# A two-layer decoder on eight cores: the place of a projection between score matmuls, and the engine that copies transposed attention

## The chip, the cores and the metric

The kernel runs on the 8 cores of one Trainium2 chip, four cores on each of two dies. Every core computes 2 of the 16 sequences and nothing is exchanged between cores. The metric is the device time of the slowest core, in microseconds (us). TensorE multiplies matrices into PSUM; VectorE, ScalarE and GpSimd work on tiles; SyncE issues the DMAs. In the rows TensorE is PE (its weight loads PEld), VectorE DVE, ScalarE ACT, GpSimd POOL.

## What is computed

The reference is two decoder layers over x of shape (16, 128, 256), each with an attention, a second mixing step and a feed-forward step, with a residual and a layer norm after each step. The change touches the first of the six steps alone, a differential attention with 16 query heads on 4 key heads:

```python
q = (x @ Wq).reshape(B, T, H, 2 * DH).transpose(0, 2, 1, 3)   # H = 16, DH = 16
k = (x @ Wk).reshape(B, T, KV, 2 * DH).transpose(0, 2, 1, 3)  # KV = 4
q1, q2 = _rope(q[..., :DH]), _rope(q[..., DH:])               # k1, k2 likewise
a1 = softmax(q1 @ k1.T * scale + mask)
a2 = softmax(q2 @ k2.T * scale + mask)
out = (a1 - lam * a2) @ v
```

After it come a group norm, the output projection, the residual and the layer norm; then a long convolution, a mixture of experts, a second attention, a recurrence and a second feed-forward step.

## The kernel before

The first attention of a core is 8 units: unit k is sequence b = k // 4 with query row group j = k % 4, and holds 4 key heads with 2 maps of 128 by 128 each, so 8 maps. Every engine has one instruction stream, written out by hand in `program`, and semaphores order the streams against each other.

TensorE, unit k, in this order:

- `pe_scores` (L467): two mask matmuls (L477, 128 rows of the array, bf16, 512 columns) put the causal mask into two PSUM banks; then four score matmuls (L485), each on 32 rows of the array, in two pairs. The two of a pair go to different banks and different rows. Each of the second pair waits (semaphore `scored`) until the one of the first pair in its own bank is done. From unit 2 on, the masks wait for the exponentials of unit k - 2, which read the same banks.
- `project` (L333, matmuls at L342) of one item: four f32 matmuls of 128 by 128, which the trace shows as 8 records, since each f32 matmul is two. There are 10 items, for each sequence one of keys and four of queries; items 0 to 2 come ahead of unit 0, the others by the table `items = {0: [3], 1: [4], 2: [5, 6], 3: [7], 4: [8], 5: [9]}`. So unit 2 has two items, one behind the other, x16 in the trace. In unit 6 `project_values` (L351) stands in that place. A projection waits for its weights (`w_in`), its part of x (`x_in`), and the rotation of the item two before it (`roped`), which frees its PSUM bank; the values wait for the last rotation.
- `pe` (L488): from unit 3 on, four transposes (L497) of the difference map of unit k - 3, into one of two banks in turn.

VectorE, turn k, in this order: the maxima of unit k's 8 maps (`dve_max`, L424); the rotation and sum of the turn's items (`rotate`, L278, `add`, L285), in turn 6 the copy of the values (L318); the reciprocals of unit k - 1's sums (L444); the copy of the transposed difference of unit k - 4 out of PSUM (`dve_turn`, L428), for units 0 to 4; the factors of unit k - 1 (L454); the difference of unit k - 2's two maps (L464). In turn 0 the lambdas come between: two products ahead of the first maxima (L303, L305), and the signs behind them (L310 to L313).

ScalarE, unit k: 8 exponentials with their sums (`act`, L417), which wait for the maxima. After the last unit it copies the transposed differences of units 5, 6 and 7 (`act_turn`, the same L428) between other work. GpSimd multiplies unit k - 1's maps by their factors (L407).

After unit 7 TensorE goes on with convolution matmuls (L706, L707), the values of each sequence (L504), the remaining transposes and the output projection.

A transposed difference goes through `dT_ps[u % 2]`; the semaphore `dT_done` counts the copies. The transposes of unit u wait for `dT_done` at u - 1, and the values of the first sequence for 4.

Of the kernel before, what the change touches and what calls it, by code (L numbers as in the profile page):

```python
# [26 lines left out]
REP0 = H0 // KV0  # L27
# [39 lines left out]
def tokens(b):  # L67

    return slice(b * T, (b + 1) * T)
# [294 lines left out]
def heads0(nc, m, env, p0):  # L364
# [5 lines left out]
    N = B * REP0  # L370
    R = ROWS0
    VW = 2 * DH0
    DVE_TURNS = REP0 + 1
    PLACES = (0, 2, 1, 3)
    env["heads_from"] = m.taken
    negmax = m.sb("a0_negmax", [P, 2, R])
# [18 lines left out]
    dT_done = m.sem("a0_dT_done")  # L395
# [31 lines left out]
    def turn(copy, u):  # L427
        return copy(diffT[:, u // REP0, :, u % REP0, :], dT_ps[u % 2][:, :].rearrange("p (k t) -> p k t", k=KV0))  # L428

    def dve_turn(dve, k):  # L430
        if 0 <= k - 4 < DVE_TURNS:
            dve.wait_ge(turned, k - 3)
            turn(nc.vector.tensor_copy, k - 4).then_inc(dT_done, 1)

    def act_turn(act, u):
# [28 lines left out]
            nc.vector.tensor_tensor(diff[:, u % 2, :, :], pair[:, :, 0, :], pair[:, :, 1, :], ALU.add)\  # L464
                .then_inc(diff_done, 1)

    def pe_scores(pe, k):  # L467
        b, j = divmod(k, REP0)
        if k == 0:
            pe.wait_ge(env["const"], 6)  # L470
        pe.wait_ge(p0["kz_done"], b + 1)
        pe.wait_ge(p0["added"], b * p0["rows"] + j + 2)
        banks = [s_all[k % 2][:, h * BANK:(h + 1) * BANK] for h in range(2)]
        for h in range(2):
            if k >= 2:
                pe.wait_ge(exped, R * (k - 2) + R // 2 * (h + 1))
            nc.tensor.matmul(banks[h], ident_b[:, :], causal[:, :, :].rearrange("p a s -> p (a s)"),  # L477
                             start=True, stop=False)
        for at, place in enumerate((0, 2, 1, 3)):

            kv, h, i = PLACES[place], place // 2, place % 2
            c = slice(kv * VW, (kv + 1) * VW)
            if at >= 2:
                pe.wait_ge(scored, KV0 * k + at - 1)
            nc.tensor.matmul(banks[h][:, i * 2 * T:(i + 1) * 2 * T], Q[c, b, j, :],  # L485
                             kz[c, b, :, :].rearrange("p r s -> p (r s)"), start=False, stop=(at >= 2)).then_inc(scored, 1)
# [13 lines left out]
    def pe_values(pe, b):  # L500
        pe.wait_ge(p0["v_done"], 1)
        pe.wait_ge(dT_done, REP0 * b + REP0)
        for place, kv in enumerate(PLACES):
            last = nc.tensor.matmul(oT_ps[b][kv * VW:(kv + 1) * VW, :], V[:, b, kv * VW:(kv + 1) * VW],  # L504
                                    diffT[:, b, place, :, :].rearrange("p j t -> p (j t)"), start=True, stop=True)
        last.then_inc(pv_done, 1)

    return dict(units=N, act=act, dve_max=dve_max, dve=dve, pool=pool, pe_scores=pe_scores, pe=pe,
                pe_values=pe_values, act_turn=act_turn,
                oT_ps=oT_ps, pv_done=pv_done, exped=exped, rows=R)  # L510
# [1307 lines left out]
def program(nc, inp, out):  # L1818

    with ExitStack() as whole:  # L1820
# [28 lines left out]
        with ExitStack() as layer0:  # L1849
# [18 lines left out]
            pr = projections0(nc, m0, env, inp)  # L1868
            h0 = heads0(nc, m0, env, pr)
# [10 lines left out]
        def halves_of(b):  # L1880
            return env["XTh"][:, :, tokens(b)]
# [4 lines left out]
        def keep_clock(n):  # L1886


            for _ in range(n):
                nc.tensor.matmul(banks[2][:, 0:P], env["ones"][:, :], env["ones"][:, :], start=True, stop=True)  # L1890
# [98 lines left out]
        @block.scalar  # L1989
        def _(act):  # L1990
            pr["act"](act)
            for k in range(h0["units"]):
                h0["act"](act, k)
            cv["act_store"](act, 0)
            h0["act_turn"](act, 5)
            cv["act_store"](act, 1)
            mo["w_high"](act, 0)
            h0["act_turn"](act, 6)
            cv["act_store"](act, 2)
            h0["act_turn"](act, 7)  # L2000
            cv["act_store"](act, 3)
            o0["act_normalise"](act, 0)
            cv["act_store"](act, 4)
            mo["w_high"](act, 1)
            o0["act_normalise"](act, 1)
            cv["act_store"](act, 5)
            cv["act_store"](act, 6)
            ln["act"](act, LN_ATTN0, 0, env["XTf"][:, :, tokens(0)])
            cv["act_store"](act, 7)
            ln["act"](act, LN_ATTN0, 1, env["XTf"][:, :, tokens(1)])  # L2010
            mo["act_router"](act)
            mo["w_high"](act, 2)
            for b in range(B):
                ln["act"](act, LN_CONV0, b, halves_of(b))
            mo["act_power"](act)
            for u in range(mo["steps"]):
                mo["act"](act, u)
                if u - 2 in a1_early:
                    a1["w_high"](act, a1_early[u - 2])
            k1["act_prepare"](act)  # L2020
            for b in range(B):
                ln["act"](act, LN_MOE0, b, halves_of(b))
            f1["act_weights"](act)
            a1["project_read"](act, 0)
            a1["project_read"](act, 1)
            for k in range(a1["steps"]):
                a1["act"](act, k)
            a1["act_last"](act)
            for b in range(B):
                ln["act"](act, LN_ATTN1, b, env["XTk"][:, :, b, 1:T + 1])  # L2030
            k1["act"](act)
            for b in range(B):
                ln["act"](act, LN_WKV1, b, halves_of(b))
            f1["act"](act)
# [64 lines left out]
        @block.tensor  # L2099
        def _(pe):  # L2100
            def convolve(first, end):
                for h in range(first, end):
                    cv["pe_convolve"](pe, h)

            pe.wait_ge(env["ones_set"], 1)
            keep_clock(6)
            for i in range(pr["early"]):
                pr["project"](pe, i)
            for k in range(h0["units"]):
                h0["pe_scores"](pe, k)  # L2110
                for i in pr["items"].get(k, []):
                    pr["project"](pe, i)
                if k == 6:
                    pr["project_values"](pe)
                h0["pe"](pe, k)
            convolve(0, 2)
            h0["pe_values"](pe, 0)
            h0["pe"](pe, 8)
            convolve(2, 6)
            h0["pe"](pe, 9)  # L2120
            o0["pe_average"](pe, 0)
            h0["pe"](pe, 10)
            convolve(6, 8)
            h0["pe_values"](pe, 1)
            convolve(8, 11)
            o0["pe_average"](pe, 1)
            o0["pe_multiply"](pe, 0)
            convolve(11, 14)
            o0["pe_multiply"](pe, 1)
            ln["pe"](pe, LN_ATTN0, 0)  # L2130
            convolve(14, HC)
            ln["pe"](pe, LN_ATTN0, 1)
            keep_clock(2)
            for b in range(B):
                cv["pe_residual"](pe, b)
            for b in range(B):
                for lb in range(LB):
                    cv["pe_sum"](pe, b, lb)
            keep_clock(7)
            for b in range(B):  # L2140
                ln["pe"](pe, LN_CONV0, b)
            keep_clock(3)
            mo["pe"](pe)
            keep_clock(8)
            for b in range(B):
                ln["pe"](pe, LN_MOE0, b)
            keep_clock(3)
            a1["pe_first"](pe)
            for k in range(a1["steps"]):
                a1["pe"](pe, k)  # L2150
            a1["pe_last"](pe)
            keep_clock(5)
            for b in range(B):
                ln["pe"](pe, LN_ATTN1, b)

            keep_clock(6)
            for ct in range(DT):
                k1["pe_new_exponents"](pe, ct)
                k1["pe_out_exponents"](pe, ct)
            k1["pe_denominator_first"](pe, 0)  # L2160
            k1["pe_denominator"](pe, 0)
            k1["pe_numerator"](pe, 0)
            k1["pe_denominator_first"](pe, 1)
            k1["pe_denominator"](pe, 1)
            k1["pe_residual"](pe)
            k1["pe_turn"](pe, 0)
            k1["pe_numerator"](pe, 1)
            keep_clock(3)
            k1["pe_turn"](pe, 1)
            f1["pe_bias"](pe)  # L2170
            keep_clock(5)
            f1["pe_turn_normalised"](pe)
            keep_clock(1)
            f1["pe"](pe)
# [85 lines left out]
```

## Time and profile before

| | |
|---|---|
| median of the two runs | 220.15 us (219.28 to 221.02) |
| the profiled execution | 219.55 us |
| span of its slowest core, core 7 | 217.8 us |
| spans of the eight cores | 211.5 to 217.8 us |
| busy on core 7: PE, DVE, ACT, POOL | 200.9, 158.4, 110.6, 113.4 us |
| granted TensorE clock of core 7, mean | 0.953 |

The spans run from a core's first to its last instruction; the profiled execution's own time is 1.75 us above the longest. A clock of 1.00 is TensorE's full clock of 2.4 GHz, and 0.50 its half, 1.2 GHz. Times in the rows are from the start of the core's span. "x8" is the number of records merged into a row; what stands in square brackets is the idle time of the engine ahead of the row and what ended it.

### The profile page before, as it was taken

How to read it: one execution, taken by the hardware profiler on the slowest of the kernel's cores; microseconds unless marked ns; L12 is line 12 of the kernel's file. 1: busy time of each engine (PE TensorE's matmuls, PEld its weight loads, DVE VectorE, ACT ScalarE, POOL GpSimd, SP SyncE). 2: the span in 40 equal slices, each digit the busy share in tenths (PEclk: the TensorE clock that was granted, in tenths of full speed). 3: DMA queues.
4: the chain of work that ended last, by engine and by line, in shares of the span. 5: the costliest groups of instructions: out<-in, count | busy, mean ns of one | idle time of the engine just before them, and what ended most of it. 6: DMA issues, size and time to landing. Idle time of an engine off the chain costs nothing.

```text
span 217.8 us, 4183 instructions; the slowest of 8 cores (211.5 to 217.8 us)
## 1 busy us (share of the span) xinstructions
PE 200.9 (92%) x1384; PEld 175.7 (81%) x1384; DVE 158.4 (73%) x382; ACT 110.6 (51%) x367; POOL 113.4 (52%) x123
## 2 busy tenths in 40 slices
PE   7499999998998999999999999999889999889991
PEld 6455576746787989999998998999889999767790
DVE  0278468979438446696867789987989977679864
ACT  2005557897754035426260677778667856237020
POOL 3086316775664244945952266875767693127102
PEclk9855579999999999999999999999999999999999
DMA  4772899000087990182660255698689300000001
GB/s 113 201 212 48 189 225 398 11 0 0 9 323 141 291 357 26 47 309 85 198 236 0 31 186 165 182 258 301 188 251 320 108 2 5 0 0 3 0 0 48
DMA packets 19703, 29.77 MB, mean 137 GB/s; under 512 B 3009, under 2 KB 9314, under 8 KB 19682
## 3 DMA queue, kind: packets, MB, share of 16 engines
q1 hardware_dynamic: 19682, 29.51, 44.8%
q8 instruction: 11, 0.18, 0.3%
q14 instruction: 10, 0.08, 0.2%
HBM read 29.21 MB, written 0.29 MB: 135 GB/s over the span
## 4 chain that ended last, share of the span: by engine, by line
PE 65%; DVE 12%; DMA 10%; POOL 5%; issue 5%; SPq 2%; ACT 1%; POOLq 0%; DVEq 0%
PE scores L92 15%; PE scores L485 7%; DMA a_wv_raw<-in_a_wv 6%; PE bank L342 6%; PE bank L991 5%; PE bank L738 3%; DMA p_w<-in_a_w 3%; PE bank L1388 3%; PE scores L1890 2%; PE scores L81 2%; PE scores L477 2%; PE scores L706 2%; PE scores L628 2%; PE scores L991 2%; DVE X L148 2%
## 5 line engine op out<-in xcount | busy, mean ns | idle before, releaser
L417 ACT ACTIVATE a_probs<-scores,a_negmax 128x128 f32<-128x128 f32 x64 | 22.5, 379 | 10.2 <-DVE a_negmax L424 10.2
L407 POOL TENSOR_TENSOR a_scaled<-a_probs,a_factor 128x1024 f32<-128x1024 f32 x8 | 17.5, 2182 | 14.7 <-DVE a_factor L454 14.7
L1150 POOL TENSOR_TENSOR a_w_lo<-a_w_full,a_w_hi 128x512 fp32r<-128x512 f32 x16 | 21.1, 1319 | 5.7 <-ACT a_w_hi L1140 5.7
L188 POOL TENSOR_TENSOR ln_rstd<-ln_var_eps,minus_half 128x1 f32<-128x1 f32 x12 | 7.0, 585 | 31.1 <-DVE ln_var_eps L136 31.1
L834 POOL TENSOR_TENSOR m_w_lo<-m_w_raw,m_w_hi 128x1024 fp32r<-128x1024 f32 x8 | 19.0, 2378 | 7.0 <-ACT m_w_hi L826 6.6
L1222 POOL TENSOR_TENSOR a_normed<-a_probs,a_recip 128x256 f32<-128x256 f32 x16 | 11.4, 711 | 19.5 <-DVE a_recip L1283 19.5
L342 PEld LDWEIGHTS bank<-p_xT,p_w 128*128 128x128 f32 x80 | 14.5, 273 | 6.9 <-DMA p_w<-in_a_w 4.0
L1243 ACT ACTIVATE a_probs<-scores,a_negmax 128x128 f32<-128x128 f32 x32 | 11.5, 364 | 16.1 <-DVE a_negmax L1272 16.1
L342 PE MATMUL bank<-p_xT,p_w 128*128 128x128 f32 x80 | 16.6, 376 | 3.3 <-DMA p_w<-in_a_w 2.8
L1125 DVE TENSOR_TENSOR a_w_full<-a_w_raw 128x512 f32<-128x512 f32 x16 | 16.1, 1003 | 1.2 <-DMA a_w_raw<-in_a_w 1.2
L1890 PE MATMUL scores<-ones 128*128 128x128 f32 x98 | 14.3, 295 | 1.1 <-DVE ones L2038 1.1
L485 PE MATMUL scores<-p_kz,p_Q 32*128 32x256 f32 x64 | 14.6, 532 | 0.4
L1158 POOL TENSOR_TENSOR a_wv_lo<-a_wv_full,a_wv_hi 128x256 fp32r<-128x256 f32 x16 | 14.5, 903 | 0.0
L1890 PEld LDWEIGHTS scores<-ones 128*128 128x128 f32 x98 | 13.2, 208 | 1.5 <-DVE ones L2038 1.1
L875 ACT ACTIVATE m_act_g<-scores 128x256 f32<-128x256 f32 x16 | 6.1, 384 | 15.8 <-PE scores L92 15.5
L200 ACT ACTIVATE XTh<-bank 128x256 fp32r<-128x256 f32 x6 | 2.3, 384 | 23.4 <-PE bank L194 23.2
L92 PE MATMUL scores<-XTh,a_w_hi 128*128 128x256 f32 x64 | 14.1, 301 | 0.0
L417 ACT ACTIVATION_READ_ACCUMULATOR a_probs<-scores,a_negmax 128x1 f32 x64 | 13.9, 218 | 0.0
L485 PEld LDWEIGHTS scores<-p_kz,p_Q 32*128 32x128 f32 x64 | 6.3, 229 | 9.2 <-issue 4.7
L92 PE MATMUL scores<-XTh,m_w_hi 128*128 128x256 f32 x64 | 13.7, 296 | 0.0
L278 DVE TENSOR_TENSOR p_rot<-bank,p_trig 128x256 f32<-128x256 f32 x10 | 4.2, 419 | 12.1 <-DMA p_row_mask<-in_row_mask 8.6
L1182 DVE TENSOR_TENSOR a_o_lo<-a_o_full,a_o_hi 128x256 fp32r<-128x256 f32 x16 | 12.9, 807 | 0.0
(262 smaller groups left out, 636.4 us busy)
## 6 DMA issues: line engine op xcount, KB each, us to landing
a_w_raw<-in_a_w SPq DMA_DIRECT2D x16, 512.0 KB, 6.0
m_w_raw<-in_m_w SPq DMA_DIRECT2D x8, 512.0 KB, 5.1
a_wv_raw<-in_a_wv SPq DMA_DIRECT2D x8, 512.0 KB, 6.7
a_o_raw<-in_a_wo SPq DMA_DIRECT2D x16, 256.0 KB, 4.5
c_toep<-c_rows_dram SPq DMA_DIRECT2D x1, 2048.0 KB, 14.3
m_w_down<-in_m_down SPq DMA_DIRECT2D x8, 256.0 KB, 3.7
p_w<-in_a_w SPq DMA_DIRECT2D x5, 256.0 KB, 6.5
n_wo<-in_a_wo SPq DMA_DIRECT2D x1, 512.0 KB, 5.3
```

The source lines that it names most:

```text
L92: last = nc.tensor.matmul(out, weights[i](n), x[k](n), start=(i == k == n == 0), stop=(k == 1 and n == tiles - 1))
L342: last = nc.tensor.matmul(proj_ps[i % 2][:, half * T:(half + 1) * T], w[:, dt, c], xT[:, dt, tokens(b)], start=(dt == 0), stop=(dt == DT - 1))
L407: nc.gpsimd.tensor_tensor(scaled[:, u % 2, :, :], probs[:, u % 3, :, :], factor[:, u % 2, :].unsqueeze(2).broadcast_to([P, R, T]), ALU.mult)\
L417: nc.scalar.activation(probs[:, k % 3, r, :], s_all[k % 2][:, r * T:(r + 1) * T], ACT.Exp, bias=negmax[:, k % 2, r:r + 1], accum_out=sums[ ...
L485: nc.tensor.matmul(banks[h][:, i * 2 * T:(i + 1) * 2 * T], Q[c, b, j, :], kz[c, b, :, :].rearrange("p r s -> p (r s)"), start=False, stop= ...
L834: nc.gpsimd.tensor_tensor(w_lo[:, e % RING, :, :], w_raw[:, e % RAW, :, :], w_hi[:, e % RING, :, :].bitcast(F32), ALU.subtract).then_inc(w ...
L991: last = nc.tensor.matmul(out_ps[e % 2][b][:, 0:D], hid[:, e % HRING, ht, tokens(b)], w_down[:, e % DOWN, ht, :], start=(ht == 0), stop=(h ...
L1125: nc.vector.tensor_tensor(w_full[:, h % 2, :, :], w_raw[:, h % RAW, :, 0, :], w_raw[:, h % RAW, :, 1, :], ALU.mult)\
L1150: nc.gpsimd.tensor_tensor(w_lo[:, h % RING, :, :], w_full[:, h % 2, :, :], w_hi[:, h % RING, :, :].bitcast(F32), ALU.subtract).then_inc(wl ...
L1158: nc.gpsimd.tensor_tensor(wv_lo[:, c % 2, dt, :], wv_full[:, dt, :], wv_hi[:, c % 2, dt, :].bitcast(F32), ALU.subtract).then_inc(wvlo_done, 1)
L1182: nc.vector.tensor_tensor(o_lo[:, h % RING, :], o_full[:, h % 2, :], o_hi[:, h % RING, :].bitcast(F32), ALU.subtract).then_inc(olo_done, 1)
L1890: nc.tensor.matmul(banks[2][:, 0:P], env["ones"][:, :], env["ones"][:, :], start=True, stop=True)
```

## The change

- In `pe_scores` the projection of the unit (the first item of the table's list, or the values in unit 6) is called between the first and the second pair of score matmuls. In unit 2 the second item stays behind the second pair. Unit 7 has no projection, and nothing changes in it.
- VectorE copies the transposed differences of units 0, 2 and 4 only. ScalarE copies those of units 1 and 3, behind the exponentials of unit 4 and of unit 6.
- Since copies of the two engines now alternate, VectorE's copies of units 2 and 4 wait for `dT_done` at 2 and at 4.

```diff
-    DVE_TURNS = REP0 + 1
+    DVE_TURNS = (0, 2, 4)
...
     def dve_turn(dve, k):
-        if 0 <= k - 4 < DVE_TURNS:
+        if k - 4 in DVE_TURNS:
             dve.wait_ge(turned, k - 3)
+            if k > 4:
+                dve.wait_ge(dT_done, k - 4)
             turn(nc.vector.tensor_copy, k - 4).then_inc(dT_done, 1)
...
-    def pe_scores(pe, k):
+    def pe_scores(pe, k, between):
...
         for at, place in enumerate((0, 2, 1, 3)):
 
+            if at == 2:
+                between(k)
...
             for k in range(h0["units"]):
                 h0["act"](act, k)
+                if k in (4, 6):
+                    h0["act_turn"](act, k - 3)
...
+            def project_of(k):
+                if k in pr["items"]:
+                    pr["project"](pe, pr["items"][k][0])
+                if k == 6:
+                    pr["project_values"](pe)
+
...
             for k in range(h0["units"]):
-                h0["pe_scores"](pe, k)
-                for i in pr["items"].get(k, []):
+                h0["pe_scores"](pe, k, project_of)
+                for i in pr["items"].get(k, [])[1:]:
                     pr["project"](pe, i)
-                if k == 6:
-                    pr["project_values"](pe)
                 h0["pe"](pe, k)
```

## Rows read from the trace of the kernel before

**Rows 1.** Spans and mean granted clock by core.
```profile
core 1: 216.5 us, clock 0.992
...
core 7: 217.8 us, clock 0.953
```

**Rows 2.** Chain of waits, core 7: start us, us, what.
```profile
40.29 0.43 PE scores L477 x2
40.72 0.68 PE scores L485 x4
41.40 0.74 PE scores L485 x4
...
45.55 0.86 DVE a_negmax L424
```

**Rows 3.** Windows, core 7: busy by engine, then PEclk, DMA share, GB/s.
```profile
12.26:17.58 5.32, 5.27 (x20) 3.00 (x19) 5.01 (x7) 0.56 (x3) 5.32 (x4) 0.50 0.70 186
...
22.90:29.92 7.02, 6.97 (x27) 4.70 (x26) 2.93 (x7) 4.61 (x27) 1.90 (x1) 0.50 0.89 200
30.53:33.38 2.85, 2.80 (x22) 2.05 (x22) 2.78 (x8) 0.14 (x3) 1.73 (x1) 1.00 0.91 256
```

**Rows 4.** Timeline of PE, core 7.
```profile
10.39 2.07 PE L342 MATMUL bank<-p_xT,p_w 128*128 128x128 f32 x8 [2.00 <-DMA p_w<-in_a_w]
```

**Rows 5.** Core 4: timeline of PE, then two windows with columns as in rows 3.
```profile
19.41 0.59 PE L477 MATMUL scores<-causal,ident_b 128*128 128x512 bf16 x2 [3.00 <-DVE p_Q L285]
...
22.23 3.78 PE L342 MATMUL bank<-p_xT,p_w 128*128 128x128 f32 x16
...
24.00:25.00 1.00, 1.00 (x7) 1.00 (x7) 0.62 (x2) 1.00 (x8) 0.00 (x0) 0.50 1.11 201
27.60:28.20 0.60, 0.59 (x4) 0.34 (x4) 0.45 (x1) 0.00 (x0) 0.60 (x1) 1.00 1.02 410
```

**Rows 6.** Core 0: timeline of PE, then a window with columns as in rows 3.
```profile
14.44 1.58 PE L342 MATMUL bank<-p_xT,p_w 128*128 128x128 f32 x8 [1.79 <-DMA p_w<-in_a_w]
...
19.27 2.07 PE L342 MATMUL bank<-p_xT,p_w 128*128 128x128 f32 x8
...
20.50:22.50 2.00, 2.00 (x10) 1.02 (x9) 1.09 (x5) 1.86 (x11) 0.28 (x2) 0.67 1.02 338
```

**Rows 7.** Timeline of weight loads, core 7: half clock, then one whole unit at full clock.
```profile
19.84 0.54 PEld L485 LDWEIGHTS scores<-p_kz,p_Q 32*128 32x128 f32 x4 [0.77 <-PE scores L485]
21.03 1.78 PEld L342 LDWEIGHTS bank<-p_xT,p_w 128*128 128x128 f32 x8 [0.65 <-issue]
...
37.28 0.30 PEld L485 LDWEIGHTS scores<-p_kz,p_Q 32*128 32x128 f32 x4 [0.42 <-issue]
38.03 0.34 PEld L485 LDWEIGHTS scores<-p_kz,p_Q 32*128 32x128 f32 x4 [0.45 <-PE scores L485]
38.69 0.97 PEld L342 LDWEIGHTS bank<-p_xT,p_w 128*128 128x128 f32 x8 [0.33 <-issue]
39.58 0.47 PEld L497 LDWEIGHTS bank<-ident,a_diff 128*128 128x128 f32 x4
40.02 0.21 PEld L477 LDWEIGHTS scores<-causal,ident_b 128*128 128x128 bf16 x2
```

**Rows 8.** Timelines of DVE and ACT, core 7.
```profile
38.80 1.22 DVE L424 TENSOR_REDUCE a_negmax<-scores 128x8 f32<-128x1024 f32 x1 [0.15 <-PE scores L485]
39.95 0.41 DVE L278 TENSOR_TENSOR p_rot<-bank,p_trig 128x256 f32<-128x256 f32 x1
...
40.06 0.37 ACT L417 ACTIVATE a_probs<-scores,a_negmax 128x128 f32<-128x128 f32 x1 [0.47 <-DVE a_negmax L424]
...
42.73 0.24 ACT L417 ACTIVATION_READ_ACCUMULATOR a_probs<-scores,a_negmax 128x1 f32 x1
...
49.48 0.24 ACT L417 ACTIVATION_READ_ACCUMULATOR a_probs<-scores,a_negmax 128x1 f32 x1
...
50.98 0.59 ACT L428 COPY a_diffT<-bank 128x512 f32<-128x512 f32 x1 [0.77 <-DVE a_diffT L428]
```

## The prediction

> **What bounds the kernel now.** I read the spans first: core 7 is the longest and also has a low mean clock; core 1 comes next, with a high one [rows 1]. So more than one thing makes a core late, and the clock is one of them.
>
> Then the chain of waits on core 7. From 10.4 to 45.5 us it runs on TensorE: masks 0.43, first pair 0.68, second pair 0.74, with projection and transposes between, unit after unit, until VectorE's maxima of unit 7 take over [rows 2]. The unit at full clock, read from the weight loads as steps from start to start, is 0.75 (first pair to second), 0.66 (second pair to projection), 0.89 (projection to transposes), 0.44 (transposes to masks) and, by the masks' row of the chain with its switch, 0.63 (masks to the next first pair): 3.37 us [rows 2, 7]. The other engines fit inside: ScalarE idles 0.47 ahead of a unit's exponentials, VectorE 0.15 ahead of its maxima [rows 8].
>
> Then the windows. On core 7 a unit without transposes takes 5.32 us at a clock of 0.50, TensorE busy in 5.27 of it; unit 1 reads the same. Unit 2, with two projections, takes 7.02, still at 0.50; from 30.53 on the clock is 1.00 [rows 3]. The half clock is 1.2 GHz, the full one 2.4. The same stretch on the other cores is what my forecast rests on. On each of cores 1 to 7 the clock was at 0.50 through all or part of unit 2, and came back after the stretch of 16 projection matmuls in a row and the masks behind them; core 4 is shown, 0.50 at 24 to 25 us, 1.00 at 27.6 [rows 5]. Core 0 alone got it back earlier, after 8 projection matmuls and the masks of the next unit, in the stretch from 20.50 to 22.50 [rows 6].
>
> Why it is lost: TensorE stands still. Core 7 waits 2.00 us for weights at 10.39 [rows 4]; core 4 waits 3.00 us for the queries of unit 2, which VectorE adds late [rows 5], and the others of cores 1 to 6 wait there alike. The change touches neither: that sum comes from VectorE's turn 0, behind the lambdas, as before. So all eight cores should still lose the clock, in or ahead of units 1 and 2.
>
> **The change part by part.** *The moved projection, TensorE's own time.* The step from first to second pair holds a wait: 0.45 of idle weight loads, ended by the first pair itself [rows 7]. It goes. In its place stand two switches. First pair to projection: nearest row is second pair to projection, 0.66. Projection to second pair is not in the trace; nearest is masks to pair, 0.63 with 0.43 of masks in it, so 0.20 for the switch, and with the projection's 0.89 that is 1.09. Second pair to transposes 0.66 (the load row of the projection again). So 0.66 + 1.09 + 0.66 + 0.44 + 0.63 = 3.48, 0.11 more than 3.37. Lower end: the switch behind the projection is free and the wait goes for nothing, 0.75 - 0.43 of multiplying = 0.3 less; upper end: each switch costs its idle row, 0.42 + 0.33 + 0.42 + 0.33 against 0.42 + 0.45 + 0.33, 0.30 more. I take +0.1. At half clock the pair-to-pair step is 1.19 with the projection behind it and its idle 0.65 against 0.77 [rows 7]; doubling 0.11 gives about +0.2, and the first-to-second step's saving takes some back: I take +0.15 a unit.
>
> *What the clock does with the new order.* In unit 2 the 16 in a row become 8, a pair, 8. Behind the second 8 stand unit 3's masks: the one run left that resembles core 0's. In units 3 to 6 the 8 stand between two pairs, and transposes and masks (0.44 and 0.43) between two others. Of runs of 8 with masks behind them, at half clock, the trace has four: core 0's in units 0 and 1, core 7's in units 0 and 1; the clock came back after one of the four [rows 3, 6]. So I expect several of eight cores to leave unit 2 at half clock, and find nothing in units 3 to 6 like what brought it back before.
>
> The price on such a core: a unit with transposes at half clock is 5.32 + 2 x 0.44 + 0.15 = 6.35 against 3.37, so 2.98 a unit, 11.9 for units 3 to 6. Unit 7 up to its scores, 0.43 + 0.68 + 0.74 = 1.85, grows as a unit without transposes does, from 3.37 - 0.44 = 2.93 to 5.32: 1.5 more. Units 0 to 2 add 3 x 0.15 = 0.45. Together 13.8 (13.85). VectorE and ScalarE hide under it: a unit's maxima and exponentials take 4.2 us, from 38.80 to 42.97, less than 6.35. Behind unit 7 the chain returns to exponentials and convolutions; at half clock these may cost up to 2 us more, or nothing, since TensorE has waits there; I add nothing.
>
> *The copies.* ScalarE gets two at 0.59, VectorE is rid of two [rows 8]. Transposes of unit 1 are done in turn 4, before unit 4's exponentials end, so the copy waits for nothing; queued behind it are unit 5's exponentials, which need their maxima first. At full clock the idle 0.47 covers all but 0.12 each; at half clock everything. Without that cover, 0.6 each. VectorE's new waits find those copies done, since its own come a unit later, 3.37 us at least. Cost: 0; ends -0.3 (twice VectorE's idle 0.15, if its time were the path after all) and +1.2 (both copies on ScalarE's path).
>
> *New waits for the projection's own inputs.* Second pairs of units 0 and 1 now queue behind weights: core 0 waited 1.79 for them in unit 0 [rows 6]; that core has 6 us to spare against core 7 [rows 1]. The values in unit 6 wait for the rotation at 39.95 [rows 8], and would come to TensorE a first pair later than 40.72, so 0.7 us behind it. No cost, bound 0.5.
>
> The sum for core 7: 219.55 (its execution, span 217.8 and 1.75 around it) + 13.8 = 233.4. The median of the two runs is 0.6 above this execution. Should core 7 get its clock back and core 1 not, 216.5 + 1.75 + 13.8 = 232.1. I say 233.0.
>
> **A rule weighed.** The Trainium skill, TensorE: Matmul & The Clock Gate, section "What's actually happening", says that the throttled state is the default and that activity releases it. Read as busy time, this speaks for the filled wait: the clock would return sooner. This trace disagrees with that reading, as TensorE was busy in 5.27 of 5.32 us and stayed at 0.50 [rows 3]; the case it would give is rival C.
>
> **Rivals.** *A: the clock comes back after unit 2 as before.* For it: all the work is still there, only in another order. Against it: core 7's two units without a return. Then units are bound elsewhere. The second pair ends one projection later, about 1.0 us, and from its end to the masks of unit k + 2 the maxima and exponentials need 4.2 (38.80 to 42.97); half of the masks' step is 0.32, then 0.66, 1.09 and 0.74 lead to that unit's second pair's end: 7.0 us for two units, 3.5 each against 3.37. Exponentials of unit 7 end at 49.72 [rows 8]; they now end later by 1.0 + 3 x 0.13 + 0.45 and by ScalarE's copy, 0.1 to 0.6: about 2.2. Time 221.8, between 221.0 and 223.5.
>
> *B: the clock comes back in between*, after one to three of units 3 to 6, or only quicker cores keep the half clock: 219.55 + 2.2 + 1 to 3 times 2.98, that is 224.7 to 230.7, and less on cores with a shorter span.
>
> *C, not slower: the wait was what held the clock down.* Place: core 7's units 0 to 2, 17.66 us at 0.50. If the clock returned after unit 1, unit 2 would cost 2 x 0.89 + 0.75 + 0.66 + 0.63 = 3.8 instead of 7.02; 3.2 less, against A's 2.2 more: 218.6. From there core 1 sets the end too, at 216.5 + 1.75 = 218.3 and at most 2.2 on top, 220.4; with every switch free, 0.3 less in each of 7 units, 216.5. It decides from the point where the clock rises before 22.9 us on core 7. Against it: the switches, and ScalarE's loop.
>
> **How the numbers follow.** Half clock through unit 6 on a slow core: 0.63, 229 to 236.5 (less if only cores with a short span keep it, more by 2 to 3 with the convolution). B 0.12. A 0.17. C 0.08, of which 0.03 for less than 215.8, its lower end and a slip. A measurement of this kernel can tell about 2% from no change, 4.4 us. Slower by over 2% is the forecast and B: 0.75; within 2% is A and most of C: 0.22; faster 0.03. The range runs from A's middle, 222, to 237, and leaves out C, half of A and a slip above: about 0.18.
>
> **What would show it.** Right: windows over units 3 to 6 at 0.50 on the slowest core, its units about 6.3 us apart, L342 x8 between two L485 x4 in each; spans of other cores split into two sets some 10 us apart. Loads: first pair to projection near 0.66 at full clock, projection to second pair near 1.09. ScalarE's copies behind units 4 and 6 without idle time ahead of them. Wrong: PEclk 1.00 from unit 3 on every core (then A, with ScalarE's idle gone), or already in unit 2 on core 7 (C).

## The result, and the profile after

The kernel with the change takes 232.06 us (median of 11 runs, 230.38 to 235.72), the kernel before beside it on the same chip 218.46 (10 runs, 216.76 to 221.02). The ratio is 1.061, with an interval from 1.055 to 1.066: slower, by 13.6 us between the medians. The profiled execution takes 230.59, its longest span 228.8. Ratios go by a part of the runs alone, those in which neither die fell behind the other at a lower clock (four of the eleven here, one of the six in experiment 1, five of the ten in experiment 4), so they can differ from those of the medians, which go by all.

Spans and mean granted clock by core, the change in place:

```profile
core 0: 216.0 us, clock 0.974
core 1: 227.6 us, clock 0.908
core 2: 227.0 us, clock 0.914
...
core 7: 228.8 us, clock 0.908
```

Before, the two longest cores had one high and one low clock [rows 1]. Now there are two sets: cores 1, 2 and 7 at 227 to 229 us with a clock near 0.91, the five others (core 0 is shown) at 215 to 221 with 0.956 to 0.992.

A high mean here needs a second look. PEclk and these means count the time ahead of a core's first clock record as full clock. On cores 5 and 6, both at 0.992, that record stands at 30.8 us, and until then their matmuls take the times of the half clock. Core 5, timeline of TensorE, then a window:

```profile
27.24 2.08 PE L342 MATMUL bank<-p_xT,p_w 128*128 128x128 f32 x8
...
31.03 1.16 PE L342 MATMUL bank<-p_xT,p_w 128*128 128x128 f32 x8
```

```profile
27.50:28.50 1.00, 1.00 (x6) 1.00 (x7) 1.00 (x1) 0.00 (x0) 0.00 (x0) 1.00 0.76 304
```

Core 1 of the kernel before, at 0.992 in [rows 1], has its first record at 12.1 us and was at half clock until then too. The page's slices of core 7 show where the low clock lies (each digit is a fortieth of the span, 5.7 us):

```profile
PEclk9887555555999999999999999999999999999999
```

Six slices of half clock, up to 57 us, and none behind. The windows of core 7 (us, then busy time by engine, PEclk, DMA share, GB/s); the first goes from unit 0's first pair to unit 2's masks, the others from mask to mask, that is unit by unit, and the last from unit 7's masks to the values of the first sequence:

```profile
12.80:19.46 6.66, 5.17 (x35) 3.13 (x36) 6.26 (x10) 3.10 (x17) 6.09 (x6) 1.00 0.56 158
19.46:26.43 6.97, 6.97 (x27) 4.70 (x28) 3.63 (x8) 3.37 (x19) 1.90 (x1) 0.51 1.00 286
26.43:32.64 6.21, 6.21 (x24) 3.79 (x22) 2.85 (x8) 2.43 (x14) 2.27 (x1) 0.50 0.96 302
...
45.06:51.28 6.22, 6.22 (x24) 3.79 (x22) 2.74 (x7) 2.90 (x16) 2.28 (x1) 0.50 0.01 1
51.28:57.81 6.53, 6.48 (x24) 3.91 (x22) 4.23 (x10) 5.09 (x27) 3.63 (x2) 0.55 0.00 0
```

Read them against [rows 3]. Cold means at half clock here and below, warm at full clock. Before, core 7 was cold in units 0 to 2 and had its full clock from unit 3 on. Now it is warm from 12.8 us, early in unit 0, through unit 1 (first row), waits 1.49 us for unit 2's queries, loses the clock at 19.6 us, right behind that wait, and stays at half clock through units 2 to 6 and into unit 7. TensorE is busy in every one of the 6.21 us of such a unit. The chain of waits of core 7 shows one of these units (start, us, what):

```profile
32.85 0.85 PE scores L479 x2
33.70 1.16 PE scores L489 x4
34.85 2.01 PE bank L342 x8
36.86 1.15 PE scores L489 x4
38.01 1.05 PE bank L501 x4
```

In [rows 2] the masks took 0.43 and a pair 0.68 or 0.74. Here, in the new order, with the projection between the pairs, the masks take 0.85, twice as long, and a pair 1.16, 1.6 to 1.7 times as long; no other engine appears from 19.46 to 58.92. On the cores with a full clock the new order can be read by itself. Weight loads of core 0 in unit 4, to be set against the whole unit in [rows 7]:

```profile
30.71 0.30 PEld L489 LDWEIGHTS scores<-p_kz,p_Q 32*128 32x128 f32 x4 [0.42 <-issue]
31.34 0.97 PEld L342 LDWEIGHTS bank<-p_xT,p_w 128*128 128x128 f32 x8 [0.33 <-issue]
32.43 0.30 PEld L489 LDWEIGHTS scores<-p_kz,p_Q 32*128 32x128 f32 x4
33.06 0.42 PEld L501 LDWEIGHTS bank<-ident,a_diff 128*128 128x128 f32 x4 [0.33 <-issue]
```

First pair to projection 0.63, projection to second pair 1.09, second pair to transposes 0.63; from the masks of unit 4 (30.19) to those of unit 5 (33.56) it is 3.37 us, as before. The wait of 0.45 is gone and two switches stand in its place: in this unit nothing is gained and nothing lost.

ScalarE's copy behind unit 4, on the same core, with the exponentials around it (the bracket of the last row is idle time):

```profile
36.88 0.40 ACT L417 ACTIVATE a_probs<-scores,a_negmax 128x128 f32<-128x128 f32 x1
...
37.22 0.62 ACT L428 COPY a_diffT<-bank 128x512 f32<-128x512 f32 x1
38.13 0.37 ACT L417 ACTIVATE a_probs<-scores,a_negmax 128x128 f32<-128x128 f32 x1 [0.29 <-DVE a_negmax L424]
```

The copy starts without a wait, and ScalarE still stands 0.29 us behind it for unit 5's maxima. The copies cost nothing there.

One thing has no counterpart before. On all five quick cores the clock falls once more, for 3.4 us, between 44 and 51 us. Core 0, timeline of TensorE, then two windows:

```profile
43.45 0.63 PE L501 MATMUL bank<-ident,a_diff 128*128 128x128 f32 x4 [0.56 <-DVE a_diff L466]
44.71 1.19 PE L710 MATMUL scores<-c_pairs,c_toep 128*128 128x256 f32 x2 [0.64 <-ACT a_probs L417]
```

```profile
44.30:47.60 3.30, 2.89 (x12) 2.34 (x16) 1.28 (x4) 3.30 (x19) 3.13 (x2) 0.50 0.02 5
47.80:52.00 4.20, 4.06 (x28) 2.88 (x20) 3.23 (x8) 1.91 (x5) 1.90 (x1) 1.00 0.00 0
```

TensorE waits 0.56 for a difference and 0.64 for the exponentials behind unit 7, and the clock is at 0.50 from there; before, that core waited 0.38 at this place and kept its clock.

### The profile page after: what moved, and what is told of

Same layout as the page of the kernel before. It is cut to its first block, busy times and chain, and to the rows that moved or that the text cites. A ratio compares the mean times of both kernels' runs of the same rounds, so it can differ in the third digit from the quotient of the medians.

```text
span 228.8 us, 4187 instructions; the slowest of 8 cores (214.7 to 228.8 us)
## 1 busy us (share of the span) xinstructions
PE 210.7 (92%) x1384; PEld 181.1 (79%) x1384; DVE 156.8 (69%) x380; ACT 111.4 (49%) x369; POOL 113.5 (50%) x123
## 4 chain that ended last, share of the span: by engine, by line
PE 67%; DVE 11%; DMA 9%; issue 5%; POOL 4%; SPq 2%; ACT 1%; POOLq 0%; DVEq 0%
PE scores L92 14%; PE scores L489 7%; DMA a_wv_raw<-in_a_wv 6%; PE bank L342 6%; PE bank L995 5%; PE bank L742 3%; PE bank L501 3%; DMA p_w<-in_a_w 3%; PE scores L81 3%; PE bank L1392 3%; PE scores L479 3%; PE scores L1894 2%; PE scores L710 2%; PE scores L632 2%; PE scores L995 2%
## 5 line engine op out<-in xcount | busy, mean ns | idle before, releaser
L424 DVE TENSOR_REDUCE a_negmax<-scores 128x8 f32<-128x1024 f32 x8 | 9.8, 1224 | 18.0 <-PE scores L489 18.0
L1226 POOL TENSOR_TENSOR a_normed<-a_probs,a_recip 128x256 f32<-128x256 f32 x16 | 11.4, 711 | 20.7 <-DVE a_recip L1287 20.7
L342 PEld LDWEIGHTS bank<-p_xT,p_w 128*128 128x128 f32 x80 | 15.4, 286 | 7.2 <-issue 3.9
L342 PE MATMUL bank<-p_xT,p_w 128*128 128x128 f32 x80 | 17.9, 394 | 2.5 <-DMA p_w<-in_a_w 2.3
L1247 ACT ACTIVATE a_probs<-scores,a_negmax 128x128 f32<-128x128 f32 x32 | 11.4, 363 | 16.0 <-DVE a_negmax L1276 16.0
L489 PE MATMUL scores<-p_kz,p_Q 32*128 32x256 f32 x64 | 17.6, 643 | 0.1
L489 PEld LDWEIGHTS scores<-p_kz,p_Q 32*128 32x128 f32 x64 | 7.4, 282 | 8.3 <-issue 7.3
```

The costliest lines, as they stand in the source:

```text
L342: last = nc.tensor.matmul(proj_ps[i % 2][:, half * T:(half + 1) * T], w[:, dt, c], xT[:, dt, tokens(b)], start=(dt == 0), stop=(dt == DT - 1))
```

## The experiments

All times are compared with the kernel before on the same chip. Three questions: does the order or the copies cost the time; is it the clock; and what is the rest.

**1 and 2. Order alone, copies alone.** The first leaves all five copies on VectorE and moves the projections; the second puts the projections back and keeps the copies.

```diff
-    DVE_TURNS = (0, 2, 4)
+    DVE_TURNS = (0, 1, 2, 3, 4)
...
-                if k in (4, 6):
-                    h0["act_turn"](act, k - 3)
```

> The moved projection alone; all five copies stay on VectorE. Theory (the new order of TensorE's work keeps the clock at 0.50 on cores that lost it): as the changed kernel, ratio to the kernel before 1.05 to 1.065, spans of the cores in two sets some 10 us apart, units 3 to 6 some 6.2 us apart on the slow ones. Rival (ScalarE's two copies are what costs): back to 0.995 to 1.015.

231.61 us (6 runs, 228.46 to 232.37), ratio 1.067, interval 1.058 to 1.077; all six lie over 5% above the median before, 216.87. Two sets of spans again, cores 3, 4 and 6 at half clock from 20.7 us at the latest to 58.2 at the earliest. Spans and clocks of two cores:

```profile
core 3: 226.6 us, clock 0.910
...
core 5: 210.6 us, clock 1.000
```

They are three other cores than in the run above, and core 5, once it has the full clock at 12.8 us, never loses it.

```diff
-                h0["pe_scores"](pe, k, project_of)
+                h0["pe_scores"](pe, k, lambda k: None)
+                project_of(k)
```

> The two copies on ScalarE alone; every projection stands behind the second pair as before. Theory: no change, ratio 0.993 to 1.007, all cores back at 1.00 after unit 2. Rival (copies cost): 1.01 to 1.06.

217.74 us (10 runs), ratio 1.0035 (1.0003 to 1.0068). The order carries all but a trace of the loss; the copies are worth 0.35%, 0.8 us, within what counts as no change.

**3. Unit 2 alone put back.** Its two projections stand behind the second pair again, 16 records in a row; every other unit keeps the new order.

```diff
-                h0["pe_scores"](pe, k, project_of)
+                h0["pe_scores"](pe, k, (lambda k: None) if k == 2 else project_of)
+                if k == 2:
+                    project_of(k)
```

> The changed kernel, but unit 2 keeps its two projections behind the second pair, 16 matmuls in a row; units 0, 1 and 3 to 6 are as changed. Theory: the clock is 1.00 on every core from unit 3 on, and only the price at full clock is left, 0 to 3.5 us: ratio 1.00 to 1.016, no second set of spans. Rival (the order costs by itself, in each of the units 3 to 6, at whatever clock): 1.03 to 1.06.

220.46 us (4 runs), ratio 1.013 (1.004 to 1.021): 2.7 us above the kernel before by the ratio and 3.6 by the medians, where the whole change is 13.6 above by the medians. No second set: spans 211.5 to 216.8. The other runs say the same: in all four no core's mean clock is under 0.945 and no span over 219.6 us, while in each run of the change one core at least is at 0.879 to 0.908 and the longest span is 228.6 to 233.9. Core 5, timeline of TensorE, then windows behind the 16:

```profile
19.12 0.59 PE L479 MATMUL scores<-causal,ident_b 128*128 128x512 bf16 x2 [2.04 <-DVE p_Q L285]
...
21.58 3.78 PE L342 MATMUL bank<-p_xT,p_w 128*128 128x128 f32 x16
25.15 1.06 PE L479 MATMUL scores<-causal,ident_b 128*128 128x512 bf16 x2
26.14 1.22 PE L489 MATMUL scores<-p_kz,p_Q 32*128 32x256 f32 x4
27.30 1.16 PE L342 MATMUL bank<-p_xT,p_w 128*128 128x128 f32 x8
```

```profile
26.14:27.30 1.16, 1.16 (x6) 0.51 (x5) 1.13 (x5) 0.00 (x0) 0.42 (x1) 0.52 0.95 199
27.30:28.39 1.09, 1.09 (x11) 0.97 (x9) 0.10 (x1) 0.00 (x0) 1.09 (x1) 1.00 1.11 250
```

The core waits 2.04 us for the queries and loses the clock as before; the 16 and the masks bring it back for unit 3's projection, which takes 1.16 instead of 2.08. The new order in units 3 to 6 is the same as in the change, and here it runs at full clock: what was lost there was the return, not the clock anew.

**4. Unit 2 alone in the new order.** If unit 2's 16 in a row were the only thing that brings the clock back, this would cost as much as the change. If other unbroken runs of matmuls on all 128 rows do it too, the units behind, which have the old order, will.

```diff
-                h0["pe_scores"](pe, k, project_of)
+                h0["pe_scores"](pe, k, project_of if k == 2 else (lambda k: None))
+                if k != 2:
+                    project_of(k)
```

> Only unit 2's projection stands between the pairs; units 0, 1 and 3 to 6 have theirs behind the second pair, so that from unit 3 on a projection, four transposes and the next masks run in a row. Theory in its narrow form (only 16 projection matmuls in a row bring the clock back): units 3 to 6 stay at 0.50 on some cores, ratio 1.04 to 1.06. Theory in its wide form (any longer unbroken run of full-array matmuls does): the clock comes back about one unit later than before, 0 to 3.5 us, ratio 1.00 to 1.016. Rival (the order costs by itself): 1.00, as one unit of seven is changed.

219.62 us (10 runs, 216.36 to 221.89), ratio 1.0017 (0.9965 to 1.0068), and 1.013 by the medians. The narrow form falls. The time fits the wide form and the rival alike; the clock speaks for the wide form. Cores 2, 4 and 6 do leave unit 2 at half clock, and get it back one or two units later. Core 4, timeline of TensorE, then windows of units 3, 4 and 5:

```profile
30.34 2.07 PE L342 MATMUL bank<-p_xT,p_w 128*128 128x128 f32 x8
32.21 1.06 PE L501 MATMUL bank<-ident,a_diff 128*128 128x128 f32 x4
33.49 0.63 PE L479 MATMUL scores<-causal,ident_b 128*128 128x512 bf16 x1 [0.22 <-ACT a_probs L417]
...
36.51 2.08 PE L342 MATMUL bank<-p_xT,p_w 128*128 128x128 f32 x8
38.38 1.06 PE L501 MATMUL bank<-ident,a_diff 128*128 128x128 f32 x4
39.23 0.69 PE L479 MATMUL scores<-causal,ident_b 128*128 128x512 bf16 x2
```

```profile
26.89:33.49 6.60, 6.33 (x24) 4.01 (x23) 4.29 (x13) 4.21 (x25) 2.28 (x1) 0.50 0.96 327
33.49:39.23 5.74, 5.69 (x21) 3.71 (x21) 2.42 (x5) 2.47 (x15) 2.28 (x1) 0.50 0.30 92
39.23:42.70 3.47, 3.42 (x23) 2.21 (x22) 2.81 (x7) 2.09 (x12) 2.28 (x1) 0.97 0.00 0
```

In the old order 8 projection matmuls, 4 transposes and 2 masks stand in one stretch with no 32-row score matmul among them. The second such stretch, at 36.51, brings the clock back at 39.4. The change cuts both: unit 2's sixteen, and this one in every later unit.

**5 and 6. The clock by force.** 14 f32 matmuls of ones (28 records) go to a free PSUM bank behind unit 1's projection: into the changed kernel, and into the kernel before. They are extra work whose output nobody reads.

```diff
+        def fill(n):
+            for _ in range(n):
+                nc.tensor.matmul(banks[4][:, 0:P], env["ones"][:, :], env["ones"][:, :], start=True, stop=True)
...
+                if k == 1:
+                    fill(14)
```

> The changed kernel, order and all, with 14 more matmuls of ones by ones (128 by 128, into a bank that nothing reads before unit 3's transposes overwrite it) behind unit 1's projection, where TensorE stood waiting for unit 2's queries. Theory (the standing time loses the clock, and the new order then keeps it lost): the clock stays at 1.00 through units 2 to 6, or is back by the end of the added matmuls; no second set of spans, ratio 1.00 to 1.02. Rival (the order costs by itself): 1.05 to 1.065 as the changed kernel, or more by the added 3 us.

Six runs, against 216.88 us for the kernel before: 220.44, three from 222.91 to 223.16, and 243.53 and 245.34. Only the first would count for a ratio, so none is given, and what follows on the time is weak by itself. In the profile every core is at 1.00 from 28.1 us at the latest through unit 6. Core 5, timeline of TensorE:

```profile
22.00 5.72 PE L1899 MATMUL bank<-ones 128*128 128x128 f32 x28
27.55 0.59 PE L479 MATMUL scores<-causal,ident_b 128*128 128x512 bf16 x2
```

The fill costs this core 5.5 us, and the masks behind it take 0.59 instead of 1.06. With up to 5.5 us of useless work on a core, four of the six runs are 3.6 to 6.3 us above the kernel before; the change alone is 13.6 above.

> The kernel before with the same 14 added matmuls. Theory: cores that lost the clock for 6.8 us at units 1 and 2 no longer do, and win some 3 us there; those that never waited lose 3 us; the slowest core decides: ratio 0.985 to 1.000. Rival (the clock at units 1 and 2 is not on the path, since VectorE sets the pace there): 1.00 to 1.015.

218.42 us against 216.88, ratio 1.0037 (0.9979 to 1.0094): no change, though the printed mean clocks are 0.989 to 1.000 on every core. The expected gain did not come. The fill takes 3.1 to 3.3 us on a core that is warm already. Most cores of the kernel before are cold for some 7 us (core 4 from 20.1 to 27.0), which costs at most half of that, 3.5. And the longest core of this run, core 2 at 217.8 us, was not warm: its printed 1.000 again leaves out the time ahead of its first clock record, at 26.8 us, and the fill ran mostly at half clock.

```profile
23.06 5.09 PE L1895 MATMUL bank<-ones 128*128 128x128 f32 x28
```

The masks behind it start at 27.99, so the fill cost this core 4.9 us, and the core that set the time kept the half clock of units 0 and 1, which the fill comes too late to mend.

**8. Less fill, earlier, in the kernel before**: 6 behind item 1 and 12 behind unit 1.

```diff
+                if i == 1:
+                    fill(6)
...
+                if k == 1:
+                    fill(12)
```

> The kernel before with 6 added matmuls behind item 1, where cores wait for weights, and 12 behind unit 1's projection. Theory: cores that lost the clock early, at 8 to 13 us, keep it as well; ratio 0.98 to 1.00. Rival (the 1.3 us of added matmuls come on top where the weights are there early): 1.000 to 1.012.

217.73 us, ratio 1.0006 (0.9967 to 1.0045). Again printed clocks near 1.00 and no gain; cores 0 and 6 lose the clock once more in unit 2, for 3.4 us. No version tried beats the kernel before.

**7, 9, 10 and 11. What the new order costs at full clock.** Experiment 3 left 1.3%. These put more units back, always with the copies of the change. The edit is that of experiment 3 with another set of units put back: 2 and 6 in the seventh, 0 to 2 in the ninth, 2 to 6 in the tenth, 0 to 2 and 6 in the eleventh.

> As the kernel with unit 2 put back, and unit 6's values also behind its second pair; units 0, 1 and 3 to 5 stay as changed. Theory of the price at full clock (the last units' scores end a projection later, so ScalarE's exponentials of units 6 and 7 end some 1 to 1.5 us later, and TensorE waits for them): ratio falls from 1.013 to 1.003 to 1.009, and no core loses the clock at 43 to 48 us. Rival (the price is spread over all units, as switches of 0.1 us): 1.010 to 1.013.

220.11 us, ratio 1.0125 (1.0079 to 1.0172), no better than experiment 3: the theory that the price lies with unit 6's values, at the end, missed its 1.003 to 1.009. The longest cores are 6 and 7. Core 7, timeline of TensorE, then windows:

```profile
14.54 1.16 PE L342 MATMUL bank<-p_xT,p_w 128*128 128x128 f32 x8 [2.89 <-DMA p_w<-in_a_w]
```

```profile
14.54:17.00 2.46, 2.46 (x14) 1.39 (x14) 1.27 (x3) 0.20 (x1) 1.24 (x3) 0.83 0.89 223
17.00:29.00 12.00, 11.95 (x44) 7.63 (x44) 7.99 (x15) 8.43 (x47) 5.42 (x5) 0.50 0.59 143
```

Unit 0's projection waits 2.89 us for its weights, now with the second pair queued behind it, and the clock is at half from 16.2 to 29.8 us. Core 6 waits 2.19 at the same place.

> Units 0, 1 and 2 as in the kernel before; the projections of units 3 to 5 and unit 6's values between the pairs, the copies as changed. Theory W (what is left at full clock is mostly the new wait of unit 0's second pair for the weights of item 3, which holds up the first maxima on cores whose weights land late): ratio 0.998 to 1.006. Theory E (it is mostly the end, where the last scores come a projection later): 1.006 to 1.013.

219.26 us, ratio 1.0102 (1.0048 to 1.0155): in the band of theory E, above that of theory W.

> Only units 0 and 1 have their projection between the pairs; 2 to 6 as in the kernel before, copies as changed. Theory W: ratio 1.006 to 1.013, the slowest cores being those that wait for weights in unit 0. Theory E: 0.998 to 1.005.

218.91 us, ratio 1.0134 (1.0067 to 1.0201): just above the band of theory W, far above that of theory E, so neither theory accounts for both runs. Less the copies' 0.35%, units 0 and 1 alone cost about 1%. Its longest core, 0, waited only 0.57 us for unit 0's weights. The next, core 4 at 216.4 us, did not wait for them at all, and was at half clock from the start to 30.4 us (unit 1's 8 records took 2.08). So the wait is not shown to be the whole of it; a longer half clock in units 0 to 2 is a rival that no run here sets apart.

> Only units 3 to 5 have their projection between the pairs, the values and units 0 to 2 as before. Theory W: as with units 3 to 6 or lower, 0.998 to 1.004. Theory E: 1.000 to 1.006, below units 3 to 6 by 0.003 or more, with no clock lost at 43 to 48 us where units 3 to 6 lose it.

218.11 us, ratio 1.0051 (1.0017 to 1.0084), in the band of theory E, and no core loses its clock between 40 and 48 us; with unit 6 moved as well (the ninth), cores 0, 2 and 3 do, for 3.4 us each. The parts, 1.3% for units 0 and 1 and 0.5% for units 3 to 5, each with the copies' 0.35% in it, and some 0.5% for unit 6, do not simply add to experiment 3's 1.3%; with intervals of this width the split stays open.

**12. Eight records of fill, behind unit 2.** The change as it is, and 4 f32 matmuls of ones behind unit 2's second projection: 16 records in a row again, without undoing any of the new order.

```diff
+                if k == 2:
+                    fill(4)
```

> The changed kernel, order and all, with 4 matmuls of ones by ones (8 records) behind unit 2's second projection, so that 16 records and unit 3's masks stand in a row again; the added work is 0.9 us at full clock and 1.7 at half. Theory (that row is what brings the clock back): 1.00 on every core from unit 3 on, no second set of spans, ratio 1.010 to 1.025. Rival (the clock's return has to do with where the projection stands, or the order costs by itself): 1.05 to 1.07.

224.26 us (5 runs, 222.87 to 225.85), ratio 1.026 (1.020 to 1.033), a little above the expected band. Every core has the full clock from 33.0 us at the latest, and there is no second set. In all five runs no core's mean clock is under 0.936 and no span over 224.1 us. Core 5, timeline of TensorE, then windows:

```profile
25.20 2.08 PE L342 MATMUL bank<-p_xT,p_w 128*128 128x128 f32 x8
27.07 1.92 PE L1899 MATMUL bank<-ones 128*128 128x128 f32 x8
28.77 1.03 PE L479 MATMUL scores<-causal,ident_b 128*128 128x512 bf16 x2
```

```profile
28.77:29.73 0.96, 0.96 (x3) 0.15 (x1) 0.54 (x1) 0.74 (x5) 0.94 (x1) 0.55 1.06 189
29.73:33.00 3.27, 3.27 (x23) 2.15 (x22) 0.77 (x1) 0.00 (x0) 1.34 (x1) 1.00 1.00 252
```

Adding 1.7 us of useless work (27.07 to 28.77) takes 7 to 8 us off the time: 1.061 becomes 1.026. Of all runs this one says most directly that the loss is the clock's missing return. What is left, some 5.7 us by the ratio, is more than experiment 3's 2.7 and the fill's 1.7 together; the rest was not traced.

## Why the prediction was right or wrong

**Direction and cause: right.** The order costs the time, the copies don't (experiments 1 and 2); it costs it through a half clock in units 2 to 6 (the windows above), and it does so because neither unit 2 nor a later unit brings the clock back (3, 4 and 12). The two sets of spans are there, 9.0 us apart by their medians (227.6 and 218.6) where some 10 was said.

**Price of a cold unit: right.** 6.35 was forecast, 6.21 measured. Core 7's units 3 to 6, from masks at 26.43 to masks at 51.28, take 24.85 us; before they took 13.58, from 29.92 to 43.50. That is 11.3 more, against the 11.9 of the sum.

**The sum for core 7: its terms missed.** The forecast added 0.45 for units 0 to 2, on the ground that this core would be cold there as in the execution before. It was warm in units 0 and 1 this time, and unit 3's masks came 3.5 us earlier than before. Unit 7, masks to values, grew by 2.1 (4.47 to 6.53), not 1.5, and what lies behind the values by another 1.2, which was set at nothing. So the core lost 11.0 us of span, not 13.8. By the medians the loss is 13.6, and 233.0 stands near 232.06; since the two profiled executions differ by 11.0, that does not confirm the terms, and so close a hit is in part luck. Core 1 is the cleaner test, as its masks of unit 3 came at the same time in both runs (25.81 and 25.74): its units 3 to 6 took 11.4 us more, unit 7 up to the values 2.6 more, and what lies behind the values 2.8 less, so that its span grew by 11.1. The price of the cold units holds on both cores; unit 7 was priced too low, and what follows it was not nothing, and not of one sign.

**The switches: each step near, the sum too high.** 0.63 and 1.09 for the two steps around the projection were forecast as 0.66 and 1.09. The unit came out at 3.37 where nothing held it up, and 3.48 was said: the term of 0.11 is nothing.

**Copies at nothing: right within the bounds given.** The ratio of 1.0035 is 0.8 us, between the ends of -0.3 and +1.2.

**"No cost, bound 0.5" for the waits on weights: wrong.** The argument was that core 0 waited 1.79 us and had time to spare. It named the right place but priced the wrong thing: what is queued behind the wait now includes unit 0's second pair and with it the maxima and the rotations. In the run of the change, core 4 waited 2.20 us there and was at half clock from 15.4 to 29.1. Moving units 0 and 1 alone costs about 1% without the copies (experiment 10), some 2 us, against a bound of 0.5; that the weights are the cause on every core is argued from rows, not shown, and core 4 of that run speaks against it.

**Rival A, the clock back as before, at 221.8:** experiment 3 is this case made on purpose, and it lies 2.7 us above the kernel before by the ratio, where A added 2.2. Its units were to be 3.5 us; core 0 shows 3.37, 3.66 and 3.53, the longer ones waiting for exponentials ahead of their masks. A's mechanism fits these units; what failed is its condition.

**How many cores: several, as said, but the odds were off.** Three stayed cold in the profiled run of the change and three others in experiment 1; over all recorded runs of the change, one to six cores have spans above 224 us. One is enough, since the slowest core decides: in the run of 232.06 us core 6 alone is that long (230.3). In the profiled run all eight were cold in unit 2; five came back at unit 3's masks or first pair, between 26.9 and 30.8 us, behind the run of 8 that the text named as the one left. With one return in four tries, as counted there, two would have; a fifth try in the same trace, core 7's run of 8 and masks from 10.39 us [rows 4], failed as well. Why core 4 returns and core 7 not, on the same instructions, stays open.

**"Why it is lost: TensorE stands still": not on every core.** Cores 5 and 6 were cold in unit 2 without having lost anything. They had the half clock from the start to 30.8 us, with no wait above 0.72 us behind the first microsecond. The same gap in the printed clock misled the opening contrast: core 1 of the kernel before was not long in spite of a high clock, as it was at half clock up to 12.1 us and from 22.3 to 25.8. What a cold start costs is not measured here, and it was in none of the terms.

**The rule weighed.** Core 7 at half clock is busy in 6.21 of 6.21 us of a unit and stays there for five units, so busy time alone did not release it. The Trainium skill, TensorE: Matmul & The Clock Gate, section "What's actually happening", says that activity releases the throttle, and that the number of cold matmuls differs from run to run of one kernel. The runs agree with the second: which cores are long, and how many, differs among the runs of the change. They bear out the first in part: in experiments 3, 4, 5 and 12 the clock rose during an unbroken run of matmuls on all 128 rows or about a microsecond behind it, and on core 7 of the change the same work with score matmuls in between, as busy, did not bring it back. No run here tests score matmuls on 32 rows by themselves.

## What to carry to other kernels

Before a matmul block is split or moved, look at the granted clock around it, and check a printed clock against the time of a known group of matmuls, as the print can leave out a cold start. A run of dense matmuls may be what ends a cold stretch that an earlier wait began, and cutting it up can cost far more than the wait that the cut fills. Filling an idle 0.45 us on a busy TensorE gained nothing here, as the filler brought a switch each way; compare the step before and after from one loaded weight to the next. And when an instruction with an input from DMA moves up, list all that now queues behind its wait, on that engine and on those that it feeds.

## What the runs showed of the hardware

- A cold stretch lasted 38 us on a TensorE that hardly stood idle (core 7, 19.6 to 57.2 us, 0.50 throughout). With 8 records more in one place every core had its full clock by 33.0 us (experiment 12).
- A core can run at half clock from its first matmul on without a long wait: cores 5 and 6 of the change up to 30.8 us, with 8 projection records at 2.05 to 2.08 us each time and no wait above 0.72 us behind the first microsecond.
- Which cores stay cold changes from run to run with one and the same program: cores 1, 2 and 7 in the profiled run of the change, core 6 alone in its run of 232.06 us.
- Two short waits, 0.56 and 0.64 us with four transposes between, were followed by 3.4 us of half clock ahead of the convolution (core 0). With units 0 to 2 and 6 in the old order, no core lost it there (experiment 11); what unit 6's order has to do with it was not followed further.
- A clock of 1.00 through units 2 to 6 on every core brought the kernel before nothing (experiment 6; in experiment 8 all but 3.4 us of it on two cores): the work that bought it took about the time that it gave back. That explanation is argued from the fill's own time, 3.1 to 3.3 us on a warm core and 4.9 on the longest core of experiment 6, not shown.
